# Unread TensorE products in two waits of a two-layer attention and expert kernel

## What was changed

`keep_clock` issues `n` products of `XH` (the high part of the normed tokens) with itself into a bank of PSUM that nothing reads before it is overwritten. It is called with nine of them after the first projections of `heads`, in both layers and ahead of the first scores, and with fourteen after the last product of the last expert. `cols` is 384 on the odd cores, 512 on the even ones.

```diff
+def keep_clock(nc, out, g, n):
+    cols = out.shape[-1]
+    for _ in range(n):
+        nc.tensor.matmul(out, g["XH"][:, 0, 0:P], g["XH"][:, 1, 0:cols], start=True, stop=True)
...
             queries(0)
             if layer == 0:
                 keys(0)
+            keep_clock(nc, t_ps[0][:, 0:w.T], g, 9)
             for h in range(HEADS):
...
                 gating(e - 1)
             if e >= 2:
                 down(e - 2)
+        pe.wait_ge(s.scaled, EXPERTS)
+        keep_clock(nc, self.ups[0][:, 0, :], self.g, 14)
```

## The program it belongs to

```python
x = L0_attn_x                        # (4, 512, 256)
xn = layernorm(x)
s = attention0(xn)                   # 16 heads, causal, rope, low-rank queries and keys
g = silu(experts(xn))                # 1 shared + 7 routed experts, the best 2 of each token count
x = x + s * g
xn = layernorm(x)
s = attention1(xn)                   # 16 heads, causal, rope, rms norms of the low-rank vectors
g = silu(down(silu(gate(xn)) * up(xn)))   # weights from a table of 16 values and indices
x = x + s * g
```

## Where the time went without the edit

| what | value |
|---|---|
| median of 3 runs | 416.1 us (416.01 to 418.81) |
| the profiled execution: its own time | 416.89 us |
| its span on the slowest core (core 1) | 414.5 us |
| spans of the odd cores (1, 3, 5, 7) | 414.5, 411.2, 412.8, 413.0 us |
| spans of the even cores (0, 2, 4, 6) | 402.4, 400.7, 408.3, 407.6 us |
| mean granted TensorE clock, core 1 | 0.887 |
| busy: TensorE, ScalarE, VectorE, GpSimd | 323.6, 241.1, 210.1, 114.9 us |

### One profiled run, no edit

How to read it: one execution, slowest core, us unless ns; L and a number is a source line. 1 busy time by engine, 2 the same in 40 slices (tenths; PEclk the granted TensorE clock), 3 DMA queues, 4 the chain that set the end, 5 groups by cost and what they waited for, 6 DMA issues and landing times. The chain is left out here.

```text
span 414.5 us, 5538 instructions; the slowest of 8 cores (400.7 to 414.5 us)
## 1 busy us (share of the span) xinstructions
PE 323.6 (78%) x1695; PEld 233.9 (56%) x1695; DVE 210.1 (51%) x477; ACT 241.1 (58%) x620; POOL 114.9 (28%) x108
## 2 busy tenths in 40 slices
PE   4763756797686799897877597955799999969993
PEld 3653544575464567886866486633466665645551
DVE  1538667668565723479999724255443333411111
ACT  4375447866878555886867327548566666652100
POOL 1024541633644422463633000202232222100000
PEclk9565858978999999999999856966999999999997
DMA  5530123105000041285523043000000000000001
GB/s 128 221 125 5 44 72 116 47 19 150 18 0 5 1 129 51 77 279 162 176 90 125 2 123 132 0 0 0 0 2 1 2 1 2 1 2 0 2 0 43
DMA packets 12690, 24.36 MB, mean 59 GB/s; under 512 B 2272, under 2 KB 6768, under 8 KB 12656
## 3 DMA queue, kind: packets, MB, share of 16 engines
q1 hardware_dynamic: 12656, 23.96, 18.3%
HBM read 23.55 MB, written 0.41 MB: 58 GB/s over the span
## 5 line engine op out<-in xcount | busy, mean ns | idle before, releaser
L921 ACT ACTIVATE first_hd_probs<-first_hd_s_ps,first_hd_negmax 128x128 f32<-128x128 f32 (+2 forms) x96 | 45.0, 470 | 36.6 <-DVE first_hd_negmax L994 36.2
L321 ACT ACTIVATE first_all_lut_leaf<-first_all_lut_bits,first_all_lut_table,first_all_lut_steps 128x268 f32<-128x268 uint8 x112 | 58.7, 598 | 0.0
L994 DVE TENSOR_REDUCE first_hd_negmax<-first_hd_s_ps 128x1 f32<-128x128 f32 (+2 forms) x96 | 37.2, 418 | 37.5 <-PE first_hd_s_ps L824 36.5
L832 PE MATMUL first_hd_t_ps<-first_all_identity,first_hd_probs 128*128 128x128 f32 x192 | 36.5, 288 | 24.1 <-ACT first_hd_probsT L928 17.1
L832 PEld LDWEIGHTS first_hd_t_ps<-first_all_identity,first_hd_probs 128*128 128x128 f32 x192 | 22.2, 144 | 40.3 <-issue 28.0
L1057 POOL TENSOR_TENSOR first_hd_RS<-first_hd_RS,first_at0i_sin 128x384 f32<-128x384 f32 x16 | 16.6, 1039 | 81.9 <-DVE first_hd_RS L989 81.7
L928 ACT ACTIVATE first_hd_probsT<-first_hd_t_ps 128x128 f32<-128x128 f32 (+2 forms) x48 | 17.3, 388 | 18.5 <-PE first_hd_t_ps L832 18.4
L928 ACT ACTIVATE first_probsT<-first_hd_t_ps 128x128 f32<-128x128 f32 (+2 forms) x48 | 17.0, 385 | 14.9 <-PE first_hd_t_ps L832 14.9
L1057 POOL TENSOR_TENSOR first_hd_RS<-first_hd_RS,first_loaded_ahead 128x384 f32<-128x384 f32 x8 | 8.0, 995 | 61.2 <-DVE first_hd_RS L989 61.2
L823 PE MATMUL first_hd_s_ps<-first_at0i_KE,first_hd_QE 128*128 128x128 f32 (+2 forms) x48 | 18.0, 482 | 8.7 <-POOL first_at0i_KO L1062 6.2
L988 DVE TENSOR_TENSOR first_all_gate<-first_hd_fold_ps,first_at0i_cos 128x384 f32<-128x384 f32 x16 | 8.8, 553 | 28.1 <-PE first_hd_fold_ps L78 28.1
(11 more groups left out here) (246 smaller groups left out, 853.2 us busy)
## 6 DMA issues: line engine op xcount, KB each, us to landing
first_weights_to_fold<-in_fold SPq DMA_DIRECT2D x8, 640.0 KB, 4.6
first_at0i_stage_fold<-in_fold SPq DMA_DIRECT2D x8, 448.0 KB, 3.5
first_all_lut_index<-in_index SPq DMA_DIRECT2D x4, 536.0 KB, 4.7
first_at_moe_raw_up<-in_w_up SPq DMA_DIRECT2D x8, 256.0 KB, 3.6
first_at_moe_raw_gate<-in_w_gate SPq DMA_DIRECT2D x8, 256.0 KB, 3.4
first_at_moe_raw_down<-in_w_down SPq DMA_DIRECT2D x8, 256.0 KB, 2.9
first_at0i_stage_plain<-in_plain SPq DMA_DIRECT2D x8, 192.0 KB, 3.0
first_plain<-in_plain SPq DMA_DIRECT2D x1, 1024.0 KB, 7.4
```

The costliest lines, as they stand in the source:

```text
L321: nc.scalar.activation(out, lut_bits(g, 0, chunk), ACT.Identity, bias=g["table"][:, 2 * i:2 * i + 1], scale=g["steps"][:, i:i + 1]).then_i ...
L832: mm = nc.tensor.transpose(t_ps[n % 2][:, j * P:(j + 1) * P], PR[:, h % BACK, starts[i] + j, :], ident[:])
L921: nc.scalar.activation(PR[:, h % BACK, starts[i]:starts[i + 1], :], score(h, i).rearrange("p (j n) -> p j n", j=SEES[i]), ACT.Exp, bias=NM ...
L994: nc.vector.tensor_reduce(NM[:, h % BACK, i:i + 1], score(h, i), AX.X, ALU.max, negate=True).then_inc(s.max_done, 1)
```

## Measured

Faster: a run takes 1.1% less time than it did.

The change makes the kernel a little over one per cent faster: 412.94 us (median of 4 runs, 411.69 to 431.96) against 416.64 us before (416.01 to 418.81), ratio 0.989 with a 95% interval of 0.984 to 0.994. The run of 431.96 us was disturbed, with four cores at a granted clock of 0.82, and is left out of the ratio, as is one of 415.10 us in the fourth experiment.

What follows compares the result with a forecast made beforehand. The prediction took TensorE to bound the kernel where the change acts first. From 416.1 us it took off 5 for the stage between the layers and 0.5 for layer 1, giving 410.6 us, range 406.5 to 414.5.

Steps and rivals of the forecast that it cites:

- The fourteen products cost nothing and leave 1.4 to 1.8 us idle: End of the experts: fourteen products end near 235.2, within TensorE's 4.07 us wait, leaving some 1.4 to 1.8 us idle.
- With so little idle time the clock stays up: Stage between the layers: the clock, 1.00 in an earlier 4 us stretch with 2.14 us busy, was expected to stay up.
- 11.3 us at half speed become 5.7; 5 of the 5.6 us saved arrive: Norm's sums and first folds between the layers: 11.3 us become about 5.7; ScalarE and VectorE hold a little, 5 counted.
- the norm's later pause: Later pause in the stage between the layers: the clock falls there again and the pause stays; no separate size given.
- Layer 0 gains nothing from its nine products: Ahead of layer 0's first scores: products take near 2.9 of 6.15 us, leave over 3 us idle, and gain nothing.
- Layer 1 gains 0.5 us on average, up to 2.4 if the clock holds: Ahead of layer 1's first scores: products take 1.7 of 4.45 us, leave 2.7; perhaps 0.5 us gained, up to 2.4.

Runs made afterwards that it cites:

- the fourth experiment: The full change with eighteen products in layer 0 and sixteen in layer 1 ahead of the first scores, fourteen kept; 414.32 us, ratio 0.9893 to the kernel before.

## Looking back

### Why the prediction was right in its sum and wrong in one step

The main cause, shown: the fourteen products at the end of the experts keep TensorE's clock high over the barrier, so that the stage between the layers, which TensorE bounds at its start, begins at a granted clock of 1.00 instead of 0.50. With them alone the kernel took 412.43 us against 417.48 (ratio 0.9886, interval 0.9866 to 0.9906), as much as the whole change (0.989, 0.984 to 0.994). The way from that stage's first sum to its first product on normed data fell from 18.1 to 12.9 us on the mean of the four odd cores.

Point by point:

- *The fourteen products cost nothing and leave 1.4 to 1.8 us idle.* Right. They took 2.60 us and left 1.63 us, and the first sum came 4.06 us after the last product of the experts, as before.
- *With so little idle time the clock stays up.* Right, on all four odd cores of each of the three profiled kernels with fourteen products. With four products in their place, which left 3.36 us, the clock was low at the first sums on all four odd cores and the kernel took 416.14 us, 3.7 us more than with fourteen alone. The Trainium skill says in "TensorE: Matmul & The Clock Gate", Part 1, that throttled is the default state and that activity releases it. The traces agree as far as they go: products whose result nobody reads kept the clock at 1.00.
- *11.3 us at half speed become 5.7; 5 of the 5.6 us saved arrive.* Right, and nearly in size. The work from the first sum to the end of the variance's sums took 6.07 us instead of 11.36, so 5.3 us were saved, and 5.1 us of them arrived at the first product on normed data. In the norm's later pause behind ScalarE, 2.85 us idle, the clock still fell on three of the four odd cores, as forecast. On the fourth it fell 2.0 us after the pause, and its stretch was the shortest (11.9 us). From the first product on normed data to the first scores of layer 1 took 30.8 us before and 30.7 after.
- *Layer 0 gains nothing from its nine products.* The time agrees: with the nine products in both layers and no others the ratio is 0.9999 (0.9975 to 1.0022). Layer 0 was not measured apart from layer 1.
- *Layer 1 gains 0.5 us on average, up to 2.4 if the clock holds.* This step failed, in its reason. The 0.5 us is too small to be told from nothing by that interval, which is some 1 us to either side. The 2.4 us, for which no row was given, did not come. With the nine products alone the first scores of layer 1 began at the high clock on all four odd cores, though it fell 1.0 to 1.5 us later. With sixteen products in that wait the clock was at 0.97 to 1.00 from the first scores of the even head to those of the odd head, and still the odd head's came 17.4 us after the stage's first projection, as before, and the kernel took 414.32 us (ratio 0.9893), no less than with the nine. The prediction took TensorE for the engine that sets the pace there. ScalarE and VectorE set it: ScalarE makes sixteen leaves of table weights until 12.1 us after the first projection, VectorE picks from them and takes its first maximum at 14.7 us, in all six kernels profiled. On the two odd cores of that kernel where no slow stretch followed, the way from the first projection to the last stage was 96.5 us, as on two odd cores of the kernel before with slow first scores. On the other two TensorE waited over 4 us for the exponentials, the clock fell in that wait, and the way took 98.6 us.

By the sum, 5.5 us were to be saved; the last stage began 4.8 us earlier in the profiled executions (371.3 to 366.5 us). That is 5.1 us in the stage between the layers and 0.6 us behind it, less 1.0 us by which the experts ended later. The 0.6 us cannot be put down to the nine products of layer 1, since with the fourteen alone the first projection of layer 1 was as far from the last stage (97.1 us on the mean of the odd cores, against 97.7 before). The 1.0 us lies ahead of the fourteen products. The stage between the layers began at 235.4 to 236.7 us in the three kernels with products in layer 0 and at 234.4 to 235.5 us in the three without, in one profiled execution of each, so a small cost of the products in layer 0 is not excluded. The predicted 410.6 us lies 0.4% under the measured ratio's 412.1 (0.989 of 416.64).

### What to carry to other kernels

Before filling a wait of TensorE to keep its clock, ask of the work behind it what it waits for. It pays where TensorE alone bounds what follows (here the norm's sums and the folds, 5.1 us for fourteen products), and not where another engine has a fixed amount of work ahead of its use of the result. Having some products in the wait is not enough: fourteen, with 1.63 us left idle behind them, kept the clock, and four, with 3.36 us left, lost all of it. These runs do not part the length of the filler from the idle time behind it. And follow a faster stretch to the next wait, since what ends sooner waits longer, and the clock can be lost there instead.

### What the runs showed of the hardware

- The same idle time does not always have the same result. Behind the nine products of layer 1 the clock fell on all eight odd cores of the two kernels that have them, but not at the same point. On six cores, idle for 2.88 to 2.90 us (five) and 3.56 us (one), the first scores began at the high clock (0.46 us for the first two products) and it fell 1.0 to 1.5 us later. On two cores, idle for 3.17 and 3.27 us, it fell 2.1 to 2.2 us into the wait and the scores began at the low clock (0.76 and 0.77 us). In the norm's pause, 2.85 us idle, it fell on three odd cores of the changed kernel and held on one until 2.0 us behind the pause. In layer 0 the first scores began high after 4.47 and 4.50 us idle on two cores. A gap of 1.63 us behind the fourteen products kept the clock on 12 of 12 odd cores and one of 3.36 us behind four lost it on 4 of 4, but these runs give no sharp limit.
- How long the clock stays low varies as well. After 4.06 us idle at the barrier, with the nine products alone, it was low for 13.7 us on three odd cores, although TensorE worked without a pause from the first sum on, and for 3.4 us on the fourth. These three needed 18.0 to 18.2 us from the first sum of the stage between the layers to its first product on normed data, and the fourth 13.6. The Trainium skill, "TensorE: Matmul & The Clock Gate", Part 1, says that the number of slow products at a kernel's start differs from run to run; here the length of a slow stretch differs between cores of one execution.
